# Query and key parts spilled one by one into a scratch laid out as the stacks, and read back in eight wider reads

## What was changed

The scratch becomes (query or key, part, feature in head, head, token) instead of (query or key, feature, part, token), so that one partition's row of a stack (8 heads x 512 tokens, 8 KB) is contiguous in it. Each part is written in a transfer of its own (six of 128 KB instead of two of 384 KB), as soon as it exists. The six slots are permuted, with the same pairs of parts, so that slots of one part lie side by side where possible; a run of neighbouring slots is read in one transfer that repeats the source. The reads of a part follow when both its writes have landed: three reads for part 0 (two, one and three slots), three for part 1 (one, one and two) and two for part 2 (one slot each). The bytes written and read stay the same.

```diff
-Q_PARTS = (0, 0, 1, 0, 1, 2)
-K_PARTS = (0, 1, 0, 2, 1, 0)
+Q_PARTS = (2, 1, 0, 0, 1, 0)
+K_PARTS = (0, 0, 0, 1, 1, 2)
+Q_RUNS = (((2, 2), (5, 1)), ((1, 1), (4, 1)), ((0, 1),))
+K_RUNS = (((0, 3),), ((3, 2),), ((5, 1),))
...
-        spilled, stacked = sig("spilled", 16 * 2), sig("stacked", 16 * 2 * len(Q_PARTS))
+        spilled = [sig(f"spilled{p}", 16 * 2) for p in range(PARTS)]
+        stacked = sig("stacked", 16 * sum(len(runs) for runs in Q_RUNS + K_RUNS))
...
             def stack(b):
 
+                def spill(i, p):
+                    sp.dma_start(parts_dram[i, p].rearrange("d h t -> h d t"), qk_part[:, i, p, :]
+                                 ).then_inc(spilled[p].sem, 16)
+
+                def gather(p):
+                    sp.wait_ge(spilled[p].sem, spilled[p].at(b))
+                    for i, (to, runs) in enumerate(((q_stack, Q_RUNS[p]), (k_stack, K_RUNS[p]))):
+                        for n, many in runs:
+                            rows = parts_dram[i, p:p + 1].broadcast_to([many, HD2, NH2, T])
+                            sp.dma_start(to[n * HD2:(n + many) * HD2, :, :].rearrange("p h t -> p (h t)"),
+                                         rows.rearrange("n d h t -> n d (h t)")).then_inc(stacked.sem, 16)
+
                 if later(b):
                     sp.wait_ge(stacked.sem, stacked.at(b, 0))
                 for i in (0, 1):
+                    sp.wait_ge(hqk_done.sem, hqk_done.at(b, i + 1))
+                    spill(i, 0)
+                for i in (0, 1):
+                    sp.wait_ge(qk_part2.sem, qk_part2.at(b, i + 1))
+                    spill(i, 1)
+                gather(0)
+                for i in (0, 1):
                     sp.wait_ge(qk_part3.sem, qk_part3.at(b, i + 1))
-                    sp.dma_start(parts_dram[i], qk_part[:, i, :, :]).then_inc(spilled.sem, 16)
-                sp.wait_ge(spilled.sem, spilled.at(b))
-                for i, (to, parts) in enumerate(((q_stack, Q_PARTS), (k_stack, K_PARTS))):
-                    for n, part in enumerate(parts):
-                        sp.dma_start(to[n * HD2:(n + 1) * HD2, :, :],
-                                     parts_dram[i, :, part, :].rearrange("(h d) t -> d h t", d=HD2)
-                                     ).then_inc(stacked.sem, 16)
+                    spill(i, 2)
+                gather(1)
+                gather(2)
...
                         if later(b):
-                            act.wait_ge(spilled.sem, spilled.at(b, 0))
+                            for p in range(PARTS):
+                                act.wait_ge(spilled[p].sem, spilled[p].at(b, 0))
...
-    parts = nc.dram_tensor("parts", (2, D, PARTS, T), BF16, kind="Internal").ap()
+    parts = nc.dram_tensor("parts", (2, PARTS, HD2, NH2, T), BF16, kind="Internal").ap()
```

## What the kernel has to compute

```python
q = jnp.concatenate(qs, axis=1)   # (b, 512, 128); quarter e uses the first 128 >> e features
k = jnp.concatenate(ks_, axis=1)
dh = d // h                       # 128 // 8 = 16
q = q.reshape(b, t, h, dh).transpose(0, 2, 1, 3)
k = k.reshape(b, t, h, dh).transpose(0, 2, 1, 3)
attn = jnp.einsum('bhqd,bhkd->bhqk', q, k) * scale
attn = jax.nn.softmax(attn, axis=-1)
attn_out = jnp.einsum('bhqk,bhkd->bhqd', attn, v)
```

## Where the time went without the edit

| | before |
|---|---|
| median of three runs | 1396.56 us (1392.81 to 1401.53) |
| span of the profiled execution | 1396.4 us |
| PE matmul busy | 990.6 us (71%) |
| VectorE busy | 903.0 us (65%) |
| ScalarE busy | 530.0 us (38%) |
| GpSimd busy | 559.4 us (40%) |
| chain that ended last: DMA k_stack<-parts, SPq L446, DMA parts<-qk_part | 5%, 3%, 1% of the span |
| idle of PE before the 256 matmuls psD<-k_stack,q_stack | 93.3 us, of which 69.4 us ended by DMA k_stack<-parts |
| share of 16 DMA engines' span, hardware queue | 10.1% |
| parts<-qk_part | 16 transfers, 384 KB each, 2.3 us to landing |
| q_stack<-parts, k_stack<-parts | 48 transfers each, 128 KB each, 4.4 and 7.4 us to landing |

### Profiler output for the unedited kernel

How to read it: one execution, slowest core, us unless ns; L and a number is a source line. 1 busy time by engine, 2 the same in 40 slices (tenths; PEclk the granted TensorE clock), 3 DMA queues, 4 the chain that set the end, 5 groups by cost and what they waited for, 6 DMA issues and landing times.

```text
span 1396.4 us, 16677 instructions
## 1 busy us (share of the span) xinstructions
PE 990.6 (71%) x5289; PEld 672.4 (48%) x5289; DVE 903.0 (65%) x1831; ACT 530.0 (38%) x1386; POOL 559.4 (40%) x477
## 2 busy tenths in 40 slices
PE   3664667677678876787778786976787557758375
PEld 2543555665456545554556454654665234414211
DVE  1314755974997489766987399649974796463150
ACT  3014134036135622564146513661356024407224
POOL 5306626436433562345433635263334533400300
PEclk8956897797799788887989688978997668769558
DMA  3000000002100030003000400031000300120310
GB/s 84 1 8 0 0 8 1 1 8 54 15 1 9 31 46 0 1 16 68 0 0 8 76 0 0 8 63 13 0 0 30 46 1 1 41 34 1 63 13 8
DMA packets 32306, 26.50 MB, mean 19 GB/s; under 512 B 5040, under 2 KB 30192, under 8 KB 32240
## 3 DMA queue, kind: packets, MB, share of 16 engines
q1 hardware_dynamic: 32240, 25.75, 10.1%
HBM read 17.35 MB, written 8.39 MB: 18 GB/s over the span
## 4 chain that ended last, share of the span: by engine, by line
PE 41%; DVE 22%; issue 13%; ACT 7%; POOL 7%; DMA 6%; SPq 3%; DVEq 0%; POOLq 0%; ACTq 0%
PE psA L1249 16%; PE psD L1249 14%; DVE neg_max L1209 6%; PE psC L1249 6%; DMA k_stack<-parts 5%; PE psB L1249 3%; SPq L446 3%; DVE decay L1161 2%; DVE space_a L973 2%; DVE score L1057 1%; POOL ln_rstd L542 1%; DMA parts<-qk_part 1%; DVE acc L1123 1%; POOL qk_part L644 1%; DVE g_attnT L973 1%
## 5 line engine op out<-in xcount | busy, mean ns | idle before, releaser
L588 POOL TENSOR_TENSOR prod<-qkv 128x2048 f32<-128x2048 f32 x32 | 147.6, 4616 | 160.0 <-DVE attn_tok L1073 137.9
L595 POOL TENSOR_TENSOR prod<-score,qkv 128x2048 f32<-128x2048 f32 x32 | 143.9, 4496 | 157.2 <-ACT score L663 157.2
L1209 DVE TENSOR_REDUCE neg_max<-psD 128x1 f32<-128x512 f32 x256 | 157.0, 678 | 54.6 <-PE psD L1249 54.6
L663 ACT ACTIVATE space_d<-psD 128x512 f32<-128x512 f32 x256 | 144.4, 594 | 114.5 <-PE psD L1249 113.7
L1249 PE MATMUL psD<-k_stack,q_stack 96*128 96x512 bf16 x256 | 115.7, 504 | 93.3 <-DMA k_stack<-parts 69.4
L1249 PE MATMUL psC<-space_c 128*128 128x128 f32 x608 | 103.4, 318 | 102.3 <-DVE g_attnT L973 90.3
L1249 PEld LDWEIGHTS psC<-space_c 128*128 128x128 f32 x608 | 93.3, 226 | 113.7 <-DVE decay L1161 97.2
L1249 PE MATMUL psA<-space_a 128*128 128x128 f32 x576 | 94.7, 324 | 36.0 <-DVE space_a L973 34.4
L1249 PEld LDWEIGHTS psD<-k_stack,q_stack 96*128 96x128 bf16 x256 | 27.1, 108 | 176.5 <-DVE neg_max L1209 90.3
L1249 PEld LDWEIGHTS psA<-space_a 128*128 128x128 f32 x576 | 87.7, 234 | 45.1 <-DVE space_a L973 26.2
L663 ACT ACTIVATE join_p<-psA 128x256 f32<-128x256 f32 x48 | 18.6, 387 | 235.2 <-PE psA L1249 235.0
(11 more groups left out here) (267 smaller groups left out, 2176.9 us busy)
## 6 DMA issues: line engine op xcount, KB each, us to landing
parts<-qk_part SPq DMA_DIRECT2D x16, 384.0 KB, 2.3
q_stack<-parts SPq DMA_DIRECT2D x48, 128.0 KB, 4.4
k_stack<-parts SPq DMA_DIRECT2D x48, 128.0 KB, 7.4
x_in<-in_L_attn_x SPq DMA_DIRECT2D x8, 256.0 KB, 2.8
out<-y SPq DMA_DIRECT2D x8, 256.0 KB, 2.3
experts<-in_L_ffn_We SPq DMA_DIRECT2D x1, 512.0 KB, 8.0
w_L_attn_Wq<-in_L_attn_Wq SPq DMA_DIRECT2D x2, 64.0 KB, 2.2
w_L_attn_Wk<-in_L_attn_Wk SPq DMA_DIRECT2D x2, 64.0 KB, 2.1
```

What stands on the lines that cost most here:

```text
L588: gp.tensor_tensor(prod_qk(j), q, k, ALU.mult).then_inc(qk_done.sem, 1)
L595: gp.tensor_tensor(prod_pv(j), p, v, ALU.mult).then_inc(pv_done.sem, 1)
L663: return nc.scalar.activation(out, in_, func, **more)
L1209: ve.tensor_reduce(neg_max[:, j, h:h + 1], bank(psD, n % 3), AX.X, ALU.max, negate=True).then_inc(max_done.sem, 1)
```

## Timing with the edit

The kernel now needs 4.1% more time.

The kernel became slower: 1453.54 us (1450.27 to 1456.75, four runs) against 1397.46 us beside it, ratio 1.0407 with a 95% interval of 1.0381 to 1.0433, where 1367 us was forecast.

What follows compares the result with a forecast made beforehand. The prediction took the parts' way through the scratch as the bound, about 7 us shorter per sequence; five times 2.5 us, 5 us and twice 7 us make 31 us, less 1 us, giving 1367 us, range 1350 to 1385 us.

Steps and rivals of the forecast that it cites:

- Bound by the way through the scratch: Where the change acts, parts going through the scratch bind the kernel: 15.7 us from last part to last read.
- The sum that it made of this way in sequence 2: Last part to last read landing, 15.7 us: 2.3 us write, about 5.7 us issuing twelve reads, 8.2 us until last lands.
- A better rate from long rows and wider transfers: Stack reads: full 8 to 10 us after part 2 is ready, against some 12 us at the old rate.
- Two reads of 128 KB behind the last write: After the last write only two reads of 128 KB remain; half the reads and part 1's write go earlier.
- What of it counts: VectorE's wait before the first maxima bounds the gain: five times 2.5 us, 5 us, twice 7 us, 31 us.
- The way to the other side: 16-row transfers served worse: reads 14 us, not 12, behind six writes; 3 us a sequence, about 1418 us; slower chance 0.04.

## Review

### Why the prediction was wrong

**What happened.** The main cause is the repeated source of the wide reads. Their outermost dimension is the number of slots, 2 or 3, and such a read ran on two or three DMA engines, at 25 to 26 GB/s each. Two comparisons show it. With the wide reads cut into reads of one slot, and all else of the change kept, the kernel took 1384.9 us instead of 1453.5. And with all reads after all writes, the kernel took 1495.0 us with the repeating form and 1410.9 us with reads of the same size and target that take one block of rows (and so fill the stacks with other parts than the product needs); the busy share of the 16 engines late in the reads was 0.12 to 0.17 against 1.04 to 1.06. In the repeating form the trace has first three and then two packets open at a time, each of 8 KB in 0.31 us. The reads of two and three slots put 3 x 128 KB on each of the two busiest engines and the five reads of one slot 8 KB each on top, 424 KB; at 25 GB/s that is an estimate of 17 us. The kernel with all reads last took 22.0 us from the issue of the first read to the landing of the last; the estimate leaves out the 1.5 us before the first packet and the stretch in which the reads of one slot ran beside the wide ones. A rule of the Trainium skill agrees: "DMA: Bandwidth & Descriptors", in its section "Why a DMA increments its semaphore by 16 and not by 1", says that a transfer is split over the largest number of engines up to 16 that divides the slowest dimension of both of its sides; by that rule a source of 3 x 16 rows against a target of 48 partitions gets three, and the same rows as one block of 48 get 16. The shares of 0.12 to 0.17, which are 2 to 3 engines of 16, and of 1.04 to 1.06, which is all of them, bear it out.

**Bound by the way through the scratch: right.** The prediction had the kernel wait for the parts to get through the DRAM scratch. Busy times stayed, and the span followed the wait: VectorE's idle time before the row maxima went from 54.6 to 111.5 us, the span from 1396.4 to 1453.9. The sum that it made of this way in sequence 2 has one term too large: from the issue of the first read (637.0 us) to that of the last (642.1 us) 5.1 us pass, not 5.7; with 2.3 and 8.2 us that gives the measured 15.7. The forecast does not use that term.

**"A better rate from long rows and wider transfers": the step that failed.** The prediction took the reads to run faster in the new form. This was assumed, not read from a measurement. Rows of 8 KB alone gave 123 GB/s, the same as 1 KB rows (121 to 123 GB/s). Wider transfers did give 158 to 164 GB/s, but only as one block; in the form of the change the rate was 60 to 61 GB/s while SyncE waited for the last write.

**"Two reads of 128 KB behind the last write": right as a count, wrong as a time.** The forecast has no term for a last write that waits behind the early reads. It took 13.6 us in the change instead of the old 2.3, because some of its engines still had the early wide reads ahead of it: of the 256 packets of both writes of the last part 160 were moved within 3 us, the last 64 only 11 us after the first. The two reads behind it took another 7 us, as there were still wide reads to finish. With reads of one slot the last write still took 6.15 us. So the way from the last part to the full stack was 22.9 us in the last sequence, where 8 to 12 were forecast, and 14.5 us with reads of one slot: even without the repetition the kernel stays 18 us above the forecast of 1367 (1384.9 us).

**What of it counts: right in kind.** That a full round would give back only its 2.5 us of idle time is a bound on a gain, not on a loss: the eight sequences lost 57 us between them, about 7 us each. The gain side was seen in the run with reads of one slot: its way is 2.2 us shorter than before, VectorE's idle time before the maxima fell from 54.6 to 39.1 us, and it is 1.1% faster.

**The way to the other side: seen, with the main reason wrong and less than half the size.** The prediction gave 4% to a slower kernel. It had slower reads of few long rows, and six smaller writes in front of them, 3 us a sequence and 1418 us. The rows were not slower; fewer engines served them, and the way grew by 6.2 us in the last sequence. The writes do cost something: with the new layout, all six writes before all reads and each read of one slot, the kernel took 1425.8 us, 2% more than before, at an unchanged time for the reads (14.0 against 14.4 us).

### What to carry to other kernels

Look at the size of the outermost dimension on both sides of a transfer before counting transfers: a source repeated two or three times in an outer dimension gave up 13 or more of 16 DMA engines and made one transfer cost far more than the two or three it replaced (69 us over eight sequences, with the reads early as with all of them last). When a small write must land before the last reads, whatever was issued earlier on the same engines is ahead of it; early reads are not free. A low busy share of the DMA engines while something waits for a DMA is the sign to look for.

### What the runs showed of the hardware that was not expected

- In the last sequence, with nothing else running, reads into 16 partitions ran at 121 to 123 GB/s with all 16 engines shown busy, in rows of 1 KB (a share of 1.13) and of 8 KB (0.99) alike; reads of 48, 32 and 16 partitions mixed ran at 158 to 164 GB/s. What limits the narrow ones was not tried. A packet of 8 KB took 0.31 us while only two or three engines worked, and 1.0 us amid narrow reads on all 16.
- A write of 128 KB behind six reads of 128 KB landed in 6.15 us, behind five writes in 3.3 to 3.5 us.
- The writes of 128 KB into the layout with the heads outermost kept about eight of 16 engines busy (a share of 0.52 at 178 GB/s); the plain writes of 384 KB kept all of them busy (0.94 at 370 GB/s).
- The issue of a read that repeats its source took up to 0.78 us, of the same size as one block 0.42 us; a write that scatters a part to (head, feature) rows 0.57 us, against 0.34 us for the plain write three times as large.
